# Layer 1 of a two-layer deformable convolution: three gathered taps and six interpolated ones instead of four and five

## The chip, the cores and the metric

The kernel runs on the eight cores of one Trainium2 chip. Each core computes a quarter of one of two images. The metric is the time on the device of the slowest core, in microseconds (us); the median of three runs of the kernel before is 211.46 us (211.39 to 211.78). The profile is that of the slowest core of one execution.

A core has five engines that run their own queues and wait for each other by semaphores. TensorE (PE) multiplies matrices into the PSUM banks, and it also transposes, by a product with an identity matrix; loads of its weights are listed as PEld. VectorE (DVE) and ScalarE (ACT) work elementwise on SBUF and PSUM. GpSimd (POOL) here issues the indirect DMAs, which fetch rows of a table by a list of row numbers. SyncE (SP) issues the plain DMAs.

## The reference

Two layers follow each other on x (2 images, 32 channels, 64 x 64 pixels), each added to its input after a normalisation over groups of one channel:

```
x = x + _L0_conv_ref(_gn(x), ...)
x = x + _L1_conv_ref(_gn(x), ...)
```

Layer 0 samples the image at four learned places a pixel, weighs the samples by a softmax, projects, normalises over the batch and applies gelu. Layer 1, which is changed here, is a modulated deformable 3 x 3 convolution. For each pixel and each of nine taps a convolution gives an offset in two directions and a gate. The tap's value is the bilinear mean of the four pixels around the shifted place, times the gate, and the nine values go through a 3 x 3 convolution:

```
offset = _conv2d(x, w_p, b_p, padding=1)
m = jax.nn.sigmoid(_conv2d(x, w_m, b_m, padding=1))
...
x_off = g_lt[:, None] * gather(q_lt_x, q_lt_y) + g_rb[:, None] * gather(q_rb_x, q_rb_y) + g_lb[:, None] * gather(q_lt_x, q_rb_y) + g_rt[:, None] * gather(q_rb_x, q_lt_y)
x_off = x_off * jnp.transpose(m, (0, 2, 3, 1))[:, None]
...
return _conv2d(x_off, w_conv, None, stride=KS, padding=0)
```

## The kernel before, in words

A core's quarter of layer 1 is 1024 pixels: two groups (`NG1`) of four tiles (`TT`), each tile 128 pixels, one pixel a partition. The tiles run through one loop, 0 to 3 in group 0, then 4 to 7 in group 1.

Of the nine taps of a pixel the first four (`GT`) are gathered. The normalised image is first written to DRAM as a table, whose row holds the four corner pixels of a place with their 32 channels, 128 numbers. The rows of the table are made chunk by chunk: TensorE transposes (`make_rows`), ACT copies the even chunks and VectorE the odd ones (`copy_row`), SP sends them (`send_rows`, `send_last_rows`). POOL waits for the whole table, and then `fetch1` issues one indirect DMA for each tap of each tile. Ahead of each tile's gathers it waits until those of the tile before have landed:

```
if t or g:
    pool.wait_ge(arrived[1 + g][t - 1] if t else arrived[g][TT - 1], 16 * GT)
gather(table1, GT, g, t, arrived[1 + g][t], got1[g])
```

The wait on `used` in the same function is satisfied from the start of the program, and that on `index` needs the row numbers of the group, which VectorE makes (`indices`). When a tile's gathers have landed VectorE multiplies them by the corner weights (`weigh_corners`, L1494), and TensorE transposes and sums the four corners (`turn_samples`, L1073).

The other five taps are interpolated without a gather. `spread_columns` and `column_weights` (ACT, an Abs at L698 and a Relu at L700) make for each pixel and tap a row of weights over the 64 columns of an image line. `interpolate` (L1050) multiplies these on TensorE with the lines around the pixel, which gives a value for each of eleven possible lines (`WROWS`), two taps (a pair) in one PSUM bank pair; there are two such bank pairs, used in turn. `weigh_rows` on VectorE multiplies by the weights of the eleven lines (L1368), and adds the upper lines to the lower ones (L1375, L1378). `turn_samples` then transposes and sums what is left (L1063, L1066), ahead of the corners of the same tile. Taps 4 to 7 are two pairs in each tile. Tap 8 is alone, so the tap 8 of an even tile and of the odd tile behind it make one pair, which is done with the even tile (`pairs_of`: three pairs in an even tile, two in an odd one).

VectorE's order for each tile is: the corner product of tile t, then the multiplies and adds of tile t + 1; in group 0 the places and weights of group 1 are made in between (`second_places`). TensorE's order for tile t is: the first two pairs of tile t + 1, with pieces of other work between them, `turn_samples` of tile t, then the third pair of tile t + 1 where there is one. At the end ACT copies the turned samples (L685), TensorE multiplies them by the weights of the convolution and adds x (`convolve_samples`, L1089), ACT copies the result (L692) and SP stores it. All these orders are written out by hand.

## Time and profile before

| what | us |
|---|---|
| median of three runs | 211.46 |
| the profiled execution | 213.28 |
| its span, core 0 | 211.5 |
| spans of the other cores | 206.5 to 209.7 |
| PE busy | 158.6 |
| DVE busy | 140.5 |
| ACT busy | 45.3 |
| POOL busy | 39.0 |
| first gather of layer 1 starts | 146.95 |
| last corner product starts | 203.07 |

Of the profile we need the last third: layer 1 from the making of its table on. The busy shares of the engines are means over the whole program and tell little of this part. In a line of the timeline or of the chain of waits the first number is the start in us from the start of the span, the second the duration; in square brackets stands the idle time of the engine ahead of the instruction and what ended it. "[0.30 <-issue]" is time in which the engine waited for nothing that the profile shows. L numbers are lines of the kernel. A tile is named after its buffer, so "win" stands for several tensors of layer 1 that lie in the same memory. In the rows of matmuls the count is twice that of the program's matmuls where 32-bit data is passed through twice.

### The profile page before, as it was taken

How to read it: one execution, taken by the hardware profiler on the slowest of the kernel's cores; microseconds unless marked ns; L12 is line 12 of the kernel's file. 1: busy time of each engine (PE TensorE's matmuls, PEld its weight loads, DVE VectorE, ACT ScalarE, POOL GpSimd, SP SyncE). 2: the span in 40 equal slices, each digit the busy share in tenths (PEclk: the TensorE clock that was granted, in tenths of full speed). 3: DMA queues.
4: the chain of work that ended last, by engine and by line, in shares of the span. 5: the costliest groups of instructions: out<-in, count | busy, mean ns of one | idle time of the engine just before them, and what ended most of it. 6: DMA issues, size and time to landing. Idle time of an engine off the chain costs nothing.

```text
span 211.5 us, 3120 instructions; the slowest of 8 cores (206.5 to 211.5 us)
## 1 busy us (share of the span) xinstructions
PE 158.6 (75%) x1263; PEld 100.2 (47%) x1263; DVE 140.5 (66%) x236; ACT 45.3 (21%) x94; POOL 39.0 (18%) x42
## 2 busy tenths in 40 slices
PE   7157976769999499958996589988478477649742
PEld 2032365547669357758794244863223333324531
DVE  0326999999889967999973652769075666626510
ACT  2004513211153112610213502541204000000100
POOL 2010000300000000000000110002665556556610
PEclk9757699988999979996999956999969976985965
DMA  5999999920000000000000000282101111111100
GB/s 119 258 320 329 331 322 325 337 105 0 0 3 0 0 0 5 4 0 3 0 3 2 0 0 0 62 262 98 50 25 37 37 50 28 37 37 50 43 26 22
DMA packets 7356, 17.60 MB, mean 83 GB/s; under 512 B 962, under 2 KB 3990, under 8 KB 7208
## 3 DMA queue, kind: packets, MB, share of 16 engines
q1 hardware_dynamic: 6024, 14.89, 21.9%
q0 software_dynamic: 1024, 2.10, 3.7%
q10 hardware_dynamic: 288, 0.35, 0.7%
q8 instruction: 12, 0.20, 0.4%
q14 instruction: 8, 0.07, 0.1%
HBM read 15.00 MB, written 2.33 MB: 82 GB/s over the span
## 4 chain that ended last, share of the span: by engine, by line
PE 32%; DVE 26%; DMA 13%; POOL 13%; issue 10%; ACT 2%; SPq 2%; POOLq 1%; DVEq 0%
PE ps_x L923 15%; DVE wprod L1477 12%; POOL got L522 7%; DMA xc<-in_conv_x 6%; POOL win L522 6%; PE ps_pair L887 4%; DMA win<-table,idx 4%; DVE vprod L1452 3%; DMA got<-table,idx 3%; DVE vprod L1457 2%; PE ps_later L786 1%; DMA table<-xc 1%; PE ps_raw L1089 1%; PE ps_raw L1024 1%; DVE stats L1512 1%
## 5 line engine op out<-in xcount | busy, mean ns | idle before, releaser
L923 PE MATMUL ps_x<-early,wprod 128*128 128x128 f32 (+1 forms) x448 | 57.6, 287 | 12.7 <-DVE wprod L1477 12.7
L923 PEld LDWEIGHTS ps_x<-early,wprod 128*128 128x128 f32 (+1 forms) x448 | 51.0, 141 | 22.8 <-issue 11.3
L1477 DVE TENSOR_TENSOR wprod<-win,wwgt 128x1600 f32<-128x1600 f32 x32 | 57.2, 1818 | 0.2
L516 POOL TENSOR_TENSOR aff<-mv,power 128x1 f32<-128x1 f32 x4 | 3.7, 936 | 117.7 <-DVE mv L1220 117.7
L522 POOL DMA_INDIRECT got<-table,idx x16 | 17.2, 1075 | 32.7 <-DMA table<-xc 23.6
L632 ACT ACTIVATE ysumT<-ps_x 128x512 f32<-128x512 f32 x16 | 9.5, 596 | 55.1 <-PE ps_x L923 55.1
L1073 PE MATMUL ps_x<-early,prod 128*128 128x128 f32 x32 | 7.1, 362 | 16.9 <-DVE prod L1494 16.9
L522 POOL DMA_INDIRECT win<-table,idx x16 | 16.7, 1043 | 11.5 <-DMA win<-table,idx 5.5
L887 PE MATMUL ps_pair<-xc,wscaled 128*32 128x512 f32 (+1 forms) x96 | 15.5, 752 | 1.2 <-DMA xc<-in_conv_x 1.2
L1073 PEld LDWEIGHTS ps_x<-early,prod 128*128 128x128 f32 x32 | 4.5, 175 | 18.6 <-DVE prod L1494 18.6
L1050 PE MATMUL ps_later<-win 64*64 64x352 f32 x80 | 11.0, 630 | 1.1 <-DVE vprod L1368 0.5
L1050 PE MATMUL ps_pair<-win 64*64 64x352 f32 x80 | 10.1, 579 | 1.7 <-DVE vprod L1368 0.9
L1494 DVE TENSOR_TENSOR prod<-got,wgt 128x512 f32<-128x512 f32 x4 | 2.8, 692 | 12.1 <-DMA got<-table,idx 12.1
L1494 DVE TENSOR_TENSOR prod<-win,wgt 128x512 f32<-128x512 f32 x4 | 2.8, 693 | 10.4 <-DMA win<-table,idx 10.4
L1512 DVE BATCH_NORM_STATS2 stats<-raw_ahead 128x6 f32<-128x512 f32 x6 | 3.9, 686 | 6.6 <-DMA raw_ahead<-in_x 6.6
L1063 PE MATMUL ps_x<-early,vprod 128*128 128x128 f32 x48 | 7.0, 282 | 1.3 <-issue 0.8
L1063 PEld LDWEIGHTS ps_x<-early,vprod 128*128 128x128 f32 x48 | 5.1, 141 | 5.9 <-issue 4.1
L685 ACT ACTIVATE xc<-ps_x 128x384 f32<-128x384 f32 x4 | 2.0, 491 | 26.0 <-PE ps_x L1073 26.0
L1368 DVE TENSOR_TENSOR vprod<-ps_pair,rhat 128x704 f32<-128x704 f32 x8 | 7.1, 883 | 0.0
L1368 DVE TENSOR_TENSOR vprod<-ps_later,rhat 128x704 f32<-128x704 f32 x8 | 7.1, 883 | 0.0
L1452 DVE TENSOR_TENSOR vprod<-vprod 128x1600 f32<-128x1600 f32 (+1 forms) x4 | 6.9, 1716 | 0.0
L1375 DVE TENSOR_TENSOR vprod<-vprod 128x640 f32<-128x640 f32 x8 | 6.6, 830 | 0.3
(179 smaller groups left out, 191.6 us busy)
## 6 DMA issues: line engine op xcount, KB each, us to landing
win<-in_win_x SPq DMA_DIRECT2D x6, 640.0 KB, 17.6
xc<-in_conv_x SPq DMA_DIRECT2D x1, 2112.0 KB, 19.5
win<-in_win_x SPq DMA_DIRECT2D x6, 320.0 KB, 19.0
table<-xc SPq DMA_DIRECT2D x3, 468.0 KB
xc<-in_conv_x SPq DMA_DIRECT2D x1, 1280.0 KB, 11.7
later<-in_later SPq DMA_DIRECT2D x2, 614.0 KB, 22.7
xc<-in_conv_x SPq DMA_DIRECT2D x1, 768.0 KB, 15.2
table<-xc SPq DMA_DIRECT2D x1, 702.0 KB
```

The costliest lines, as they stand in the source:

```text
L522: pool.indirect_dma_start(into[t][:, s * P:(s + 1) * P], None, tab, bass.IndirectOffsetOnAxis(ap=idx[:, slot, k:k + 1], axis=0),).then_inc ...
L632: nc.scalar.activation(ysumT[:, c % SUMS, :], sum_bank[c % 2], ACT.Copy).then_inc(ysumT_copied, 1)
L887: last = nc.tensor.matmul(conv_bank[m][32 * j:32 * (j + 1), i0 * P:i1 * P], wscaled[0:P, b, dy, :], rows, start=(dy == 0), stop=(dy == 2))
L923: last = nc.tensor.matmul(sum_bank[c % 2][0:m, t * P:(t + 1) * P], wprod[r % WPRODS][:, at + a:at + a + m], idn[:], start=(q == 0), stop=( ...
L1050: nc.tensor.matmul(ps_dense[n % 2][W * r:W * (r + 1), h * GPIX:h * GPIX + WROWS * C], chat[g % 2][W * h:W * (h + 1), pair, slot * P + W * ...
L1063: nc.tensor.matmul(bank[:, P:2 * P], vprod[:, t % 2, r, :], idn[:], start=(r == 0), stop=(r == HALF - 1), is_transpose=True)
L1073: last = nc.tensor.matmul(bank[:, 0:P], prod[:, t % 2, q * P:(q + 1) * P], idn[:], start=(q == 0), stop=(q == CORNERS - 1), is_transpose=True)
L1368: nc.vector.tensor_tensor(dst, ps_dense[pair_number(0, t, pair) % 2][:].rearrange("p (d n) -> p d n", d=2)[:, :, 0:WROWS * C].rearrange("p ...
L1375: nc.vector.tensor_tensor(vprod[:, t % 2, 0:half, :], vprod[:, t % 2, 0:half, :], vprod[:, t % 2, HALF:WROWS, :], ALU.add).then_inc(v_adde ...
L1452: made["hats"] = mark(nc.vector.tensor_tensor(square, side[:, N:2 * N, :].unsqueeze(3).broadcast_to([P, N, SIDE, SIDE]), side[:, 0:N, :].u ...
L1477: nc.vector.tensor_tensor(wprod[r % WPRODS].rearrange("p (k n c) -> p k n c", k=PAIR, c=C), taps, wwgt[:, m % 2, w:w + PAIR * WIN].rearran ...
L1512: return nc.vector.bn_stats(stats[:, h, :], raw[:, b, h * GPIX:(h + 1) * GPIX])
```

## The change

Three taps are gathered and six are interpolated, so each tile has three pairs of its own (taps 3 and 4, 5 and 6, 7 and 8), and `pairs_of` goes. With that:

- POOL issues three gathers for a tile instead of four; the wait for the tile before stays.
- The third spread, with its Abs and Relu, covers 512 columns (four tiles) instead of 256 (two pairs of tiles).
- `vlast` holds, for each of two tiles in turn, eleven lines of two taps, and its add runs in each tile over 5 lines x 64 = 320 elements, where it ran in every second tile over 192.
- `turn_samples` sums `vlast` with three transpositions instead of two, and the corners as 96 rows instead of 128.
- The corner product has 384 elements instead of 512.
- The convolution has a third weight block (`wd2`), and the constants that are loaded grow by 32 columns.

```
-GT = 4
+GT = 3
+S0 = 4
 DT = 9 - GT
 BLOCKS1 = 3
-PAIRS = 10
-SPREADS = 3
+PAIRS_A_TILE = DT // 2
+PAIRS = TT * PAIRS_A_TILE
+SPREADS = PAIRS_A_TILE
...
-        vlast = sb("vlast", [P, 2, WROWS, C])
+        vlast = sb("vlast", [P, 2, WROWS, 2 * C])
...
-                    N = GPIX if k < 2 else GPIX // 2
-                    nc.scalar.activation(chat[u][:, k, 0:N], ps_raw[:, 0:N], ACT.Abs).then_inc(chat_abs, 1)
+                    nc.scalar.activation(chat[u][:, k, :], ps_raw, ACT.Abs).then_inc(chat_abs, 1)
...
-                    if k < 2:
-                        last = nc.tensor.matmul(ps_raw[:, :], spr[:, k, :], conv_out[g % 2][:], start=True, stop=True)
-                    else:
-
-                        for h in range(2):
-                            last = nc.tensor.matmul(
-                                ps_raw[W * h:W * (h + 1), 0:2 * P], spr[:, k, W * h:W * (h + 1)],
-                                conv_out[g % 2][:].rearrange("p (a t n) -> p a t n", t=2, n=P)[:, :, h, :],
-                                start=True, stop=True)
+                    last = nc.tensor.matmul(ps_raw[:, :], spr[:, k, :], conv_out[g % 2][:], start=True, stop=True)
...
-                            at, tap, slot = (t + h, 8, t // 2) if pair == 2 else (t, GT + 2 * pair + h, t)
-                            top = QROWS + g * GROWS + 2 * at + r + tap // 3 - 1 - REACH1
+                            tap = GT + 2 * pair + h
+                            top = QROWS + g * GROWS + 2 * t + r + tap // 3 - 1 - REACH1
...
-                        after = pairs_of(t + 1) if tile + 1 < NG1 * TT else range(0)
+                        after = range(PAIRS_A_TILE) if tile + 1 < NG1 * TT else range(0)
...
-                for pair in pairs_of(t):
-                    if not (first and t < 2):
-                        if pair == 0:
-                            dve.wait_ge(v_turned, tile - 1)
-                        elif pair == 2:
-                            dve.wait_ge(v_turned, tile)
+                if not (first and t < 2):
+                    dve.wait_ge(v_turned, tile - 1)
+                for pair in range(PAIRS_A_TILE):
...
-                nc.vector.tensor_tensor(vprod[:, t % 2, 0:half, :], vprod[:, t % 2, 0:half, :],
-                                        vprod[:, t % 2, HALF:WROWS, :], ALU.add).then_inc(v_added, 1)
-                if t % 2 == 0:
-                    nc.vector.tensor_tensor(vlast[:, :, 0:WROWS - KEPT, :], vlast[:, :, 0:WROWS - KEPT, :],
-                                            vlast[:, :, KEPT:WROWS, :], ALU.add).then_inc(v_added, 1)
+                for rows in (vprod, vlast):
+                    nc.vector.tensor_tensor(rows[:, t % 2, 0:half, :], rows[:, t % 2, 0:half, :],
+                                            rows[:, t % 2, HALF:WROWS, :], ALU.add).then_inc(v_added, 1)
```

The first place is VectorE in group 1, from the corner product of tile 4 to that of tile 5, in the kernel before (`prod` is the corner product, the two `off` rows are a check of the offsets):

```order
L1494 TENSOR_TENSOR prod<-win,wgt 128x4x4x32
L1677 TENSOR_REDUCE off_top<-ps_raw 1x1
L1679 TENSOR_SCALAR off_flag<-off_top 1x1
L1368 TENSOR_TENSOR vprod<-ps_later,rhat 128x2x11x32
L1368 TENSOR_TENSOR vprod<-ps_pair,rhat 128x2x11x32
L1375 TENSOR_TENSOR vprod<-vprod 128x640
L1494 TENSOR_TENSOR prod<-win,wgt 128x4x4x32
```

The same stretch of VectorE in the changed kernel:

```order
L1472 TENSOR_TENSOR prod<-win,wgt 128x3x4x32
L1655 TENSOR_REDUCE off_top<-ps_raw 1x1
L1657 TENSOR_SCALAR off_flag<-off_top 1x1
L1348 TENSOR_TENSOR vprod<-ps_later,rhat 128x2x11x32
L1348 TENSOR_TENSOR vprod<-ps_pair,rhat 128x2x11x32
L1348 TENSOR_TENSOR vlast<-ps_later,rhat 128x2x11x32
L1356 TENSOR_TENSOR vprod<-vprod 128x640
L1356 TENSOR_TENSOR vlast<-vlast 128x320
L1472 TENSOR_TENSOR prod<-win,wgt 128x3x4x32
```

Tile 5 is an odd tile: a multiply of a third pair and its add have come in, and the corner product has three taps instead of four.

The second place is TensorE around the same point, from the corners of tile 4 to those of tile 5, before (the rows into `ps_x` from `vprod`, `vlast` and `prod` are `turn_samples`, those into `ps_later` and `ps_pair` from `win` are pairs, that into `ps_o` is a part of the convolution of group 0):

```order
L1073 MATMUL ps_x<-early,prod 128x128 x4
L1050 MATMUL ps_later<-win 64x352 x4
L1089 MATMUL ps_o<-win,later 32x128 x8
L1050 MATMUL ps_pair<-win 64x352 x4
L1063 MATMUL ps_x<-early,vprod 128x128 x6
L1066 MATMUL ps_x<-early,vlast 128x128 x2
L1073 MATMUL ps_x<-early,prod 128x128 x4
```

The same stretch of TensorE in the changed kernel:

```order
L1056 MATMUL ps_x<-early,prod 96x128 x4
L1034 MATMUL ps_later<-win 64x352 x4
L1034 MATMUL ps_pair<-win 64x352 x4
L1072 MATMUL ps_o<-win,later 32x128 x8
L1034 MATMUL ps_later<-win 64x352 x4
L1047 MATMUL ps_x<-early,vprod 128x128 x6
L1050 MATMUL ps_x<-early,vlast 128x128 x3
L1056 MATMUL ps_x<-early,prod 96x128 x4
```

The third pair of tile 5 stands right behind the corners of tile 4, ahead of the first pair of tile 6, and `vlast` is turned in three steps.

The third place is ACT ahead of the gathers, where it makes the third spread's weights (rows into `win`) between copies of table rows (rows into `xc`), before:

```order
L675 ACTIVATE mod<-coord 128x36
L587 ACTIVATE xc<-ps_pair 128x4x4x32
L698 ACTIVATE win<-ps_raw 128x256
L700 ACTIVATE win<-win 128x256
L587 ACTIVATE xc<-ps_x 128x4x4x32
L587 ACTIVATE xc<-ps_pair 128x4x4x32
```

The same stretch of ACT in the changed kernel:

```order
L668 ACTIVATE mod<-coord 128x36
L580 ACTIVATE xc<-ps_pair 128x4x4x32
L690 ACTIVATE win<-ps_raw 128x512
L692 ACTIVATE win<-win 128x512
L580 ACTIVATE xc<-ps_x 128x4x4x32
L580 ACTIVATE xc<-ps_pair 128x4x4x32
```

The order is the same, and the two instructions on the spread are twice as wide.

## Rows read from the trace of the kernel before

**Rows 1.** Chain of waits, layer 1: start us, us, what.
```profile
146.95 1.15 POOL got L522
...
183.84 0.94 POOL win L522
...
185.08 1.30 POOL win L522
...
186.69 2.58 DMA win<-table,idx
...
189.53 1.35 POOL win L522
...
203.07 0.70 DVE prod L1494
...
207.67 0.28 ACT ysumT L692
```

**Rows 2.** Timeline of DVE beside those gathers: start, us, instruction, [idle before].
```profile
183.82 0.88 DVE L1368 TENSOR_TENSOR vprod<-ps_pair,rhat 128x704 f32<-128x704 f32 x1
...
184.74 0.82 DVE L1375 TENSOR_TENSOR vprod<-vprod 128x640 f32<-128x640 f32 x1
...
189.36 0.69 DVE L1494 TENSOR_TENSOR prod<-win,wgt 128x512 f32<-128x512 f32 x1 [3.80 <-DMA win<-table,idx]
```

**Rows 3.** Waits (total us, times, longest), and one group of instructions (busy, mean ns).
```profile
DVE prod L1494 <- DMA got<-table,idx: 12.1, 4, 5.4
DVE prod L1494 <- DMA win<-table,idx: 10.4, 4, 3.8
...
L1378 DVE TENSOR_TENSOR vlast<-vlast 128x192 f32<-128x192 f32 x4 | 1.4, 351 | 0.0
```

**Rows 4.** Timeline, the third pair of tile 2 and of tile 4.
```profile
163.22 0.89 DVE L1368 TENSOR_TENSOR vlast<-ps_later,rhat 128x704 f32<-128x704 f32 x1 [0.29 <-PE ps_later L1050]
...
174.97 0.69 DVE L1494 TENSOR_TENSOR prod<-got,wgt 128x512 f32<-128x512 f32 x1 [2.37 <-DMA got<-table,idx]
...
175.72 1.12 PE L1073 MATMUL ps_x<-early,prod 128*128 128x128 f32 x4 [2.58 <-DVE prod L1494]
...
178.44 0.89 DVE L1368 TENSOR_TENSOR vlast<-ps_pair,rhat 128x704 f32<-128x704 f32 x1 [1.17 <-PE ps_pair L1050]
```

**Rows 5.** Timeline ahead of the gathers: second and third spread.
```profile
135.16 1.02 PE L1024 MATMUL ps_raw<-conv_out,later 128*128 128x512 f32 x2
...
136.22 0.60 ACT L698 ACTIVATE win<-ps_raw 128x512 f32<-128x512 f32 x1 [0.73 <-PE ps_raw L1024]
...
137.74 0.60 PE L1028 MATMUL ps_raw<-conv_out,later 128*64 128x256 f32 x4
...
138.38 0.39 ACT L698 ACTIVATE win<-ps_raw 128x256 f32<-128x256 f32 x1 [0.30 <-PE ps_raw L1028]
...
139.98 0.60 ACT L587 ACTIVATE xc<-ps_pair 128x512 f32<-128x512 f32 x1 [0.28 <-PE ps_pair L770]
```

**Rows 6.** Timeline of the tail and its like; then stretches: busy times, granted clock, DMA.
```profile
182.76 0.66 PE L1073 MATMUL ps_x<-early,prod 128*128 128x128 f32 x4 [1.12 <-DVE prod L1494]
...
196.99 0.60 PE L1073 MATMUL ps_x<-early,prod 128*128 128x128 f32 x4
...
197.52 0.85 PE L1089 MATMUL ps_raw<-xc,later 128*32 128x128 f32 x12
...
203.82 1.11 PE L1073 MATMUL ps_x<-early,prod 128*128 128x128 f32 x4 [3.34 <-DVE prod L1494]
...
204.97 0.49 ACT L685 ACTIVATE xc<-ps_x 128x384 f32<-128x384 f32 x1 [6.68 <-PE ps_x L1073]
...
175.70:178.40 2.70, 2.68 (x16) 1.51 (x20) 1.56 (x2) 0.49 (x1) 2.09 (x3) 0.50 0.11 30
182.70:184.80 2.10, 1.50 (x16) 0.72 (x20) 2.03 (x6) 0.49 (x1) 1.77 (x2) 1.00 0.10 31
...
203.80:207.70 3.90, 3.82 (x20) 2.69 (x20) 0.00 (x0) 0.52 (x2) 0.00 (x0) 0.50 0.03 8
```

More of the change, by code:

```diff
@@ L98 @@
 MIDDLE = dict(fold_proj=P, rooms=2 * 2 * MOST, lows=2 * 2 * MOST)
-LATER = dict(conv_w1=4 * 32, above=P, grid0=12, conv_fold=27, rows=NG * TT, rows1=NG1 * TT, sel=SLOTS * C, grid1=27, grid2=27, w4=9 * C, steps1=WROWS, frame=REGION * WP, spread=SPREADS * P, wd0=C, wd=C,
+LATER = dict(conv_w1=4 * 32, above=P, grid0=12, conv_fold=27, rows=NG * TT, rows1=NG1 * TT, sel=SLOTS * C, grid1=27, grid2=27, w4=9 * C, steps1=WROWS, frame=REGION * WP, spread=SPREADS * P, wd0=C, wd=C, wd2=C,
              gamma=1, beta=1, bias1=1, inner=1)
@@ L216, in build @@
         wwgt = sb("wwgt", [P, 2, MOST * WIN])
-        prod = sb("prod", [P, 2, GT * P])
+        prod = sb("prod", [P, 2, S0 * P])
         columns_of = win_all[:, 0:TT * 9 * P + SPREADS * GPIX]
@@ L237, in build @@
         xcol = columns_of[:, 0:XROWS * C]
-        got1 = [got, [columns_of[:, XROWS * C + t * GT * P:XROWS * C + (t + 1) * GT * P] for t in range(TT)]]
+        got1 = [[got_all[:, t, 0:GT * P] for t in range(TT)], [columns_of[:, XROWS * C + t * GT * P:XROWS * C + (t + 1) * GT * P] for t in range(TT)]]
         fin = ysumT[:, 0:NG1, 0:P]
@@ L357, in build @@
         AGAIN = [(b, 2 * q + h) for b in range(B) for h in range(2) for q in range(Q)]
-        def pairs_of(t):
-            return range(3 if t % 2 == 0 else 2)
         def pair_number(g, t, pair):
-            return g * PAIRS + sum(len(pairs_of(k)) for k in range(t)) + pair
-        def pairs_done(g, t):
-            return pair_number(g, t, len(pairs_of(t)))
+            return g * PAIRS + t * PAIRS_A_TILE + pair
         def additions_done(g, t):
-            return 6 * g + sum(2 - k % 2 for k in range(t + 1))
+            return 2 * (g * TT + t + 1)
         def is_near(eng):
@@ L696, in column_weights @@
                     act.wait_ge(spread_mm, SPREADS * g + k + 1)
-                    N = GPIX if k < 2 else GPIX // 2
-                    nc.scalar.activation(chat[u][:, k, 0:N], ps_raw[:, 0:N], ACT.Abs).then_inc(chat_abs, 1)
+                    nc.scalar.activation(chat[u][:, k, :], ps_raw, ACT.Abs).then_inc(chat_abs, 1)
                     act.wait_ge(chat_abs, SPREADS * g + k + 1)
-                    nc.scalar.activation(chat[u][:, k, 0:N], chat[u][:, k, 0:N], ACT.Relu, bias=1.0,
+                    nc.scalar.activation(chat[u][:, k, :], chat[u][:, k, :], ACT.Relu, bias=1.0,
                                          scale=-1.0).then_inc(chat_in, 1)
@@ L1047, in interpolate @@
                         for h in range(2):
[L1048 to L1049 removed]
+                            tap = GT + 2 * pair + h
+                            top = QROWS + g * GROWS + 2 * t + r + tap // 3 - 1 - REACH1
                             nc.tensor.matmul(ps_dense[n % 2][W * r:W * (r + 1), h * GPIX:h * GPIX + WROWS * C],
[L1051 removed]
+                                             chat[g % 2][W * h:W * (h + 1), pair, t * P + W * r:t * P + W * (r + 1)],
                                              xcol[W * h:W * (h + 1), top * C:(top + WROWS) * C],
@@ L1064, in turn_samples @@
                                          stop=(r == HALF - 1), is_transpose=True)
-                    for a in range(0, KEPT, CORNERS):
+                    for r in range(0, HALF, 2):
                         last = nc.tensor.matmul(bank[:, 2 * P:3 * P],
-                                                vlast[:, t % 2, a:a + CORNERS, :].rearrange("p w c -> p (w c)"), idn[:],
-                                                start=(a == 0),
-                                                stop=(a + CORNERS == KEPT), is_transpose=True)
+                                                vlast[:, t % 2, r:r + 2, :].rearrange("p w n -> p (w n)"), idn[:],
+                                                start=(r == 0), stop=(r == HALF - 2), is_transpose=True)
                     last.then_inc(v_turned, 1)
@@ L1072, in turn_samples @@
                     for q in range(CORNERS):
-                        last = nc.tensor.matmul(bank[:, 0:P], prod[:, t % 2, q * P:(q + 1) * P], idn[:], start=(q == 0),
+                        last = nc.tensor.matmul(bank[0:GT * C, 0:P], prod[:, t % 2, q * GT * C:(q + 1) * GT * C], idn[:], start=(q == 0),
                                                 stop=(q == CORNERS - 1), is_transpose=True)
@@ L1779, in _lay_out @@
         for h in range(2):
-            tap, q = min(GT + 2 * k + h, 8), slice(W * h, W * (h + 1))
+            tap, q = GT + 2 * k + h, slice(W * h, W * (h + 1))
             spread[9 + tap:CONV1:32, k, q] = 1.0
@@ L1807, in _lay_out @@
                  grid1=grid1, grid2=grid2, rows=rows, rows1=rows1, sel=sel, rooms=rooms, lows=rooms - (H - 1), steps=np.broadcast_to(steps, (P, SIDE)), steps1=steps1, frame=frame,
-                 spread=spread, conv_fold=conv_fold, w4=w4, wd0=wd0, wd=wd,
+                 spread=spread, conv_fold=conv_fold, w4=w4, wd0=wd0, wd=wd, wd2=wd2,
                  gamma=around(f["L0_conv_bn_gamma"]), beta=around(f["L0_conv_bn_beta"]),
```

23 lines of the change are left out of this document (11 added, 12 removed).

## The prediction

> **What bounds the kernel now.** I read the chain of waits first, from the end backwards. From 146.95 us, the first gather of layer 1, to 203.07, when VectorE (DVE) weighs the last tile's gathers, the chain never leaves GpSimd (POOL) and its DMAs [rows 1]. The rows of tile 5 show one link: a gather starts 1.24 us after the one before it (183.84, 185.08), the last one takes 2.58 us to land, 0.26 us later the next tile begins (189.53), because the queue waits for the whole tile ahead of it. Eight tiles take 203.07 - 146.95 = 56.1 us, 7.0 each. Behind them stands a tail of 4.6 us up to the copy of the result (207.67) and the store.
>
> Second, the waits of VectorE by releaser: it sat idle 12.1 + 10.4 us ahead of its eight corner products, always for a gather [rows 3]. The first took 5.4 us, so tiles 1 to 7 have 17.1 us of slack: VectorE and TensorE are not the bound here, but this is all the room there is for more interpolation.
>
> Third, the timeline, for what a third pair costs and at which clock of TensorE [rows 4, 6], and for the stretch ahead of the first gather [rows 5].
>
> **The change part by part.** The sum is made on the profiled execution: 213.28 us, of which 211.5 is the span; the median of the runs shown is 211.46, 1.82 less. I work out a difference in the profiled execution and take it off the median.
>
> *Eight gathers fewer, 32 to 24.* Each is worth one start-to-start step, 1.24 us [rows 1]. The wait for the tile ahead stays, but it is counted from the last gather's start, so it neither grows nor shrinks: -8 x 1.24 = -9.9 us. The queue waits for nothing of VectorE in this loop: its slots were free from the start, and each group's row numbers are made early (those of group 1 soon after tile 0's corner product). So a late VectorE doesn't slow the gathers; it only counts at the last tile.
>
> *A wider third spread ahead of the table.* In before the third spread and its Abs and Relu cover 256 columns, now 512. TensorE's part was 0.60 us and a full one takes 1.02, so ScalarE (ACT) gets its input 0.42 us later [rows 5]. Its Abs grows from 0.39 to 0.60, and I take the same 0.21 for the Relu: together 0.84 us. Behind them ACT copies the last two table rows, and it waited 0.30 us ahead of the Abs (that wait stays) and 0.28 us ahead of the last copy, which covers 0.28: 0.84 - 0.28 = 0.56. The last copy releases the last rows of the table, and those release the first gather, so +0.56 us; bounds 0.42 (only TensorE's part) and 0.84 (no cover).
>
> *A third pair in every tile.* Before, every second tile had one: the ninth tap of two tiles made up that pair. Now tiles 1, 3, 5 and 7 get one more: a multiply of 0.89, a wait for TensorE ahead of it, and an add. The add of 320 elements lies between those of 192 (0.35) and 640 (0.82): 0.48 us [rows 2, 3]. The wait was 0.29 us where TensorE ran at 2.4 GHz and 1.17 where it ran at 1.2 [rows 4]. That is 1.66 to 2.54 us for each of four, 6.6 to 10.2. In tiles 2, 4 and 6 the add grows by 0.13: +0.4. The corner product falls from 512 to 384 elements; at the same slope that is 0.69 to 0.56 (bounds 0.52, in proportion, and 0.69), -0.9 over seven. The sum is 6.1 to 9.7 us. The shorter gathers take 7 x 1.24 = 8.7 of the slack. What is left of 17.1 is +2.3 us at 2.4 GHz, -1.3 at 1.2. Group 0 also has VectorE's work on group 1's places in it, so I expect VectorE to fall behind by 1 to 2 us there, without cost, and to catch up in group 1. I take 0 at the last tile; bounds 0 and +1.3. TensorE's ninth transposition of a tile and the 96-row matrices of the corner part lie in its idle time.
>
> *VectorE against the gathers.* The first gather of a tile takes 1.35 us, and the others 0.94, where it starts beside the corner product (189.53 beside 189.36), whose operands both lie in SBUF; 185.08 took 1.30 beside the add at 184.74; 183.84 took 0.94 beside a multiply that reads PSUM [rows 1, 2]. So such an instruction holds a gather until it ends. The product is shorter by 0.13, and I take that for four tiles in which VectorE is on time: -0.5 us. Where VectorE is on time the adds come after the product, two multiplies, the wait and a third, 0.56 + 0.88 + 0.88 + 0.29 + 0.89 = 3.5 us behind the tile's start, when its three gathers are out; where VectorE is late they can meet one. Bounds -1.2 (late products hold nothing) and +1.0 (every third gather of 24 waits 0.35 where before about one in three did for a shorter time).
> The Trainium skill has this in "SBUF — State Buffer", section "Who interferes with whom": a tensor_tensor with two SBUF inputs shares a read interface with GpSimd, and the later of the two blocks; it also infers that the making of descriptors is not held by it. The first agrees with the row of 1.30 us, with the inference it differs. By the inference this term would be 0 and the forecast 0.5 us higher.
>
> *The tail.* In before TensorE had idled 3.34 us ahead of the last four transpositions, and the tail ran at 0.50 of the clock, 1.2 GHz: 1.11 us for the four, and from 203.07 to 207.67 in all 4.60 [rows 1, 6]. After an idle time of 1.12 us the same four ran at 1.00 (2.4 GHz, the stretch from 182.7), and at 196.99 they took 0.60, twelve matmuls of the output 0.85 [rows 6]. Now the tile before the last hands over a third pair too: its adds end 3.5 + 0.82 + 0.48 = 4.8 us after its own product began, and nine transpositions at 0.15 (four took 0.60) bring TensorE to 6.15; the last product, 7.0 - 1.24 = 5.8 us after that one, hands over at 6.4. TensorE idles 0.2 us there instead of 3.34. That is nearest to the row after 1.12 us, so I take the fast clock: product and hand-over 0.62, transpositions 0.60, ACT's copy 0.49 with 0.10 of hand-overs, eight matmuls 8/12 x 0.85 = 0.57, 0.04: 2.42 instead of 4.60, -2.2 us. Bounds -2.2 and -0.1 (the product alone).
>
> Sum: -9.9 + 0.56 - 0.5 - 2.2 = -12.04 us; 211.46 - 12.04 = 199.4 us.
>
> **The rivals.**
> *A, the cold tail.* Everything else holds, but TensorE's clock is at 1.2 GHz when the last tile comes, on at least the slowest of eight cores. For it: after 2.58 and 3.34 us of idle time it was there. Against it: the new waits are under half of that. 199.4 + 2.1 = 201.5 us.
> *B, the interpolation becomes the bound.* TensorE stays at 1.2 GHz through layer 1, each third pair costs 2.54 us, and VectorE is 1.3 us late at the last tile, with the cold tail: 201.5 + 1.3 = 202.8 us. For it: in the stretch from 175.7 the clock was 0.50 [rows 6]. Against it: that followed 2.58 us of idle time [rows 4], which the shorter tiles take away.
> *C, slower than before.* The hand-over of the third pair sits in TensorE's order behind the transpositions of the corner product, and these behind the sums that wait for the last add: one circle through both engines per tile. If it is longer than a tile's gathers, its length counts. The last product would come later than before once VectorE is 9.9 - 0.56 = 9.3 us late, so once the added work passes 17.1 - 8.7 + 9.3 = 17.7 us; with the small terms of +0.4 and -0.9 that is 4.6 us for each of the four new pairs. The dearest row gives 2.54. At 5.2 us a pair it would be 2.4 us beyond that point, 214 us.
> *D, the gathers don't get shorter.* If the landing were paced by the rows fetched and not by the issue, the tile would keep its 7.0 us and only the front's cost would be left: 212.0 us. Against it: in the stretches of these tiles the DMA engines are busy 10 to 11% [rows 6], and a gather that was issued late (185.08) was not made up for by the next.
>
> **How the numbers follow.** Forecast 0.53 (own range 198.3 to 200.6: -0.8 with all of the hold's bound and the front at 0.42; +1.2 with holds at their upper bound), A 0.22, B 0.2, C 0.03, D 0.02. The range is 198.2 to 203.2 us: it takes in A and B with 0.4 us, and leaves out C, D and the far ends. A and B are faster than before as well, so faster by over 0.2% (0.4 us, about what a measurement of this kernel can tell from no change) has 0.95, slower 0.04 (C and most of D), within it 0.01.
>
> **What would show it.** Right: 24 gathers on POOL, starts 1.24 us apart, tiles of 5.6 to 5.8 us; the first gather half a microsecond later against the third spread; the last corner product some 9.9 us earlier; VectorE with a few us of idle time left ahead of its eight products, none or little in tiles 1 to 4; the clock at 1.00 behind the last product and some 2.4 us from there to the copy. Wrong: if VectorE doesn't wait at all ahead of the last product, the loop of the two engines is the bound (B, C); if the tail has a clock of 0.50, A; if the tiles' pitch stays near 7 us, D; if many gathers take 1.2 us and more, the hold was mis-sized.

## The result, and the profile after

The median falls from 211.62 us (211.39 to 211.79) to 198.23 us (197.76 to 198.70): a ratio of 0.9365, with an interval of 0.9335 to 0.9394. On the 211.46 us of the forecast that is 198.0 us, 1.4 less than I forecast and 0.2 below the lower end of my range. The profiled execution took 198.70 us, its span on the slowest core, now core 6, 196.9 us; the other cores took 194.7 to 196.4.

Layer 1 on the eight cores of the two profiled executions, in us, beside the forecast. The way to the first gather is counted from VectorE's instruction that makes `pos`; a hold is what a gather takes beyond the 0.945 of an undisturbed one.

| stretch | before | after | difference | forecast |
|---|---|---|---|---|
| `pos` to the first gather, median | 12.24 | 12.52 | +0.28 | +0.56 |
| first gather to last corner product, mean | 56.73 | 44.80 | -11.93 | -10.4 |
| of it: eight gathers fewer, 8 x 1.23 | | | -9.86 | -9.9 |
| of it: sum of the holds | 3.70 | 1.69 | -2.01 | -0.5 |
| of it: landings and the rest | | | -0.06 | 0 |
| last corner product to copy of the result, median | 4.55 | 2.94 | -1.61 | -2.2 |
| sum | | | -13.3 | -12.04 |

A step from gather to gather is 1.25 us on the even cores and 1.22 on the odd ones, 1.23 on the mean. The -0.06 is a small sum of larger parts: the landing between tiles 6 and 7 is 0.4 us shorter, the last landing 0.2 us longer, and neither was forecast.

The chain of waits of core 6 is the counterpart of [rows 1]; columns are the start, the duration and what it was.

```profile
145.69 0.69 POOL got L515
...
178.65 1.21 POOL win L515
...
180.16 0.94 POOL win L515
...
181.41 0.94 POOL win L515
...
187.20 2.69 DMA win<-table,idx
...
189.99 0.57 DVE prod L1472
...
190.61 0.64 PE ps_x L1056 x4
191.25 1.66 PE ps_raw L1072 x16
...
192.93 0.28 ACT ysumT L685
```

It still stays on GpSimd and its gathers from the first gather to the last product, with a step of 1.25 us inside a tile and 2.7 us to land. VectorE's waits ahead of the corner products, on the same core, are the counterpart of [rows 3] (total us, times, longest).

```profile
DVE prod L1472 <- DMA win<-table,idx: 3.0, 3, 1.3
DVE prod L1472 <- DMA got<-table,idx: 2.7, 1, 2.7
```

The 22.5 us of before are 5.7, and the three waits in group 1 are 1.3 us at most. In tiles 1 to 4 VectorE does not wait for a gather: it is late, as forecast, and is on time again from tile 5. The timeline of VectorE and GpSimd from the product of tile 4 to the first gather of tile 6 is the counterpart of [rows 2].

```profile
172.99 0.56 DVE L1472 TENSOR_TENSOR prod<-win,wgt 128x384 f32<-128x384 f32 x1
...
173.15 1.21 POOL L515 DMA_INDIRECT win<-table,idx  x1 [1.80 <-DMA win<-table,idx]
...
175.91 0.94 POOL L515 DMA_INDIRECT win<-table,idx  x1 [0.30 <-issue]
...
176.69 0.82 DVE L1356 TENSOR_TENSOR vprod<-vprod 128x640 f32<-128x640 f32 x1
...
177.43 0.48 DVE L1356 TENSOR_TENSOR vlast<-vlast 128x320 f32<-128x320 f32 x1
...
178.49 0.56 DVE L1472 TENSOR_TENSOR prod<-win,wgt 128x384 f32<-128x384 f32 x1 [0.57 <-DMA win<-table,idx]
...
178.65 1.21 POOL L515 DMA_INDIRECT win<-table,idx  x1 [1.80 <-DMA win<-table,idx]
```

A first gather now takes 1.21 us beside a product of 0.56 (before 1.35 beside 0.69). The third gather (175.91) starts 0.78 us ahead of the first add and takes 0.94: nothing holds it. Three stretches of core 6 are the counterpart of the stretches of [rows 6]. Behind the length of the stretch stand the busy times of TensorE, its weight loads, VectorE, ScalarE and GpSimd with their instructions in brackets; the last three numbers are TensorE's granted clock, the busy share of the DMA engines and GB/s.

```profile
173.00:175.40 2.40, 2.24 (x21) 1.60 (x21) 2.37 (x6) 0.49 (x1) 1.94 (x2) 1.00 0.10 27
178.40:180.60 2.20, 2.04 (x20) 1.14 (x17) 2.11 (x3) 0.49 (x1) 1.64 (x2) 1.00 0.02 6
...
190.00:192.90 2.90, 2.36 (x21) 1.83 (x20) 0.55 (x1) 0.49 (x1) 0.00 (x0) 1.00 0.01 3
```

The clock is at 1.00, 2.4 GHz, in the tail too (before 0.50); only core 0 of the eight kept a cold tail, of 4.27 us. The way to the first gather is the counterpart of [rows 5]: third spread, Abs, last table copy, first gather.

```profile
137.09 1.12 PE L1015 MATMUL ps_raw<-conv_out,later 128*128 128x512 f32 x2
...
138.25 0.60 ACT L690 ACTIVATE win<-ps_raw 128x512 f32<-128x512 f32 x1 [0.92 <-PE ps_raw L1015]
...
139.89 0.59 ACT L580 ACTIVATE xc<-ps_pair 128x512 f32<-128x512 f32 x1
...
145.69 1.13 POOL L515 DMA_INDIRECT got<-table,idx  x1 [23.08 <-DMA table<-xc]
```

### The profile page after: what moved, and what is told of

It reads as the page before. It is cut to its first block, busy times and chain, and to the rows that moved or that the text cites. A ratio compares the mean times of both kernels' runs of the same rounds, so it can differ in the third digit from the quotient of the medians.

```text
span 196.9 us, 3188 instructions; the slowest of 8 cores (194.7 to 196.9 us)
## 1 busy us (share of the span) xinstructions
PE 154.6 (79%) x1298; PEld 98.7 (50%) x1299; DVE 144.9 (74%) x244; ACT 45.9 (23%) x94; POOL 29.2 (15%) x34
## 4 chain that ended last, share of the span: by engine, by line
PE 33%; DVE 28%; DMA 13%; issue 10%; POOL 9%; ACT 3%; SPq 2%; POOLq 0%; DVEq 0%
PE ps_x L915 16%; DVE wprod L1455 13%; DMA xc<-in_conv_x 6%; POOL got L515 5%; POOL win L515 4%; PE ps_pair L879 4%; DMA win<-table,idx 4%; DVE vprod L1430 3%; DMA got<-table,idx 3%; DVE vprod L1435 2%; PE ps_raw L1015 2%; PE ps_later L778 2%; DVE stats L1490 1%; PE ps_raw L793 1%; DVE wwgt L1441 1%
## 5 line engine op out<-in xcount | busy, mean ns | idle before, releaser
L515 POOL DMA_INDIRECT got<-table,idx x12 | 12.0, 998 | 30.9 <-DMA table<-xc 23.1
L515 POOL DMA_INDIRECT win<-table,idx x12 | 12.1, 1009 | 10.5 <-DMA win<-table,idx 5.7
L1034 PE MATMUL ps_later<-win 64*64 64x352 f32 x96 | 9.8, 477 | 0.7 <-DVE vprod L1348 0.5
L1056 PE MATMUL ps_x<-early,prod 128*96 128x128 f32 x32 | 5.1, 281 | 4.1 <-DVE prod L1472 4.1
L1015 PE MATMUL ps_raw<-conv_out,later 128*128 128x512 f32 x12 | 7.3, 691 | 0.0
L1034 PEld LDWEIGHTS ps_pair<-win 64*64 64x64 f32 x96 | 2.5, 131 | 8.6 <-DVE vprod L1348 3.9
L614 ACT ACTIVATE vprod<-vprod,early 128x128 f32<-128x128 f32 (+1 forms) x20 | 6.7, 496 | 0.3
```

What stands on the lines that cost most here:

```text
L515: pool.indirect_dma_start(into[t][:, s * P:(s + 1) * P], None, tab, bass.IndirectOffsetOnAxis(ap=idx[:, slot, k:k + 1], axis=0),).then_inc ...
L614: nc.scalar.activation(hat[:, 0:2 * n, s], rel[:, 0:2 * n], ACT.Abs, bias=step[:, SIDE - 1 - s:SIDE - s]).then_inc(hat_abs, 1)
L1015: last = nc.tensor.matmul(ps_raw[:, :], spr[:, k, :], conv_out[g % 2][:], start=True, stop=True)
L1034: nc.tensor.matmul(ps_dense[n % 2][W * r:W * (r + 1), h * GPIX:h * GPIX + WROWS * C], chat[g % 2][W * h:W * (h + 1), pair, t * P + W * r:t ...
```

## The experiments

The profile of a single execution has the means and medians named below over its eight cores; times and ratios are against the kernel before in the same comparison. The loop is the way from the first gather to the last corner product, the tail the way from there to the copy of the result. Theory and rival are the two outcomes that were written down ahead of each run.

**Three gathers alone.** In the kernel before one gather of each tile is left out, and with it the fourth tap's part of the result, so the corner product is as short as in the change; the interpolation stays as it was.

```
-for s in range(S):
+for s in range(3 if S == GT and tab is table1 else S):
...
```

> The kernel before with three gathers a tile and the corner part on three taps (tap 3 is left out of the result); its interpolation, five taps in two or three pairs, stays. Theory (the gain is the eight gathers, plus gathers that VectorE holds for a shorter time, and the third pairs cost nothing): gathers -9.9 us, holds from 3.7 us in all to 2 to 2.5, so 199.8 us with the tail at 1.2 GHz and 198.2 with it at 2.4; loop from the first gather to the last corner product 44.5 to 45.5 us. Rival (the third pairs, which make VectorE late, are what took the holds away): holds stay at 3 us or more, loop 46 us or more, 200.5 us or more.

199.89 us, ratio 0.9456 (0.9405 to 0.9507). The loop is 44.74 us against 44.80 in the changed kernel. So the added third pairs make the loop no longer, and the gathers alone give its gain. The holds are 2.2 us, 0.5 of them on gathers that are not the first of a tile (changed kernel: 0.20). The tail stays at 4.13.

That the two loops are equal hides two differences. The changed kernel has 0.5 us less of holds, and a landing between tiles 6 and 7 that is 0.6 us longer (3.4 us on the mean against 2.8, for a reason that the run with more instructions below shows). So 1.5 us of the 2.0 that the holds lost come with the gathers alone, and the rest only with the third pairs. The clearest case is the third gather of tile 5, here on core 0:

```profile
175.23 0.83 DVE L1377 TENSOR_TENSOR vprod<-vprod 128x640 f32<-128x640 f32 x1
175.58 1.29 POOL L522 DMA_INDIRECT win<-table,idx  x1 [0.30 <-issue]
```

It starts 0.26 to 0.35 us into an add and takes 1.29 us and more on all eight cores. In the changed kernel the third pair's multiply moves this add back, as the timeline of core 6 above shows, and the gather takes 0.94 to 0.95 on every core.

**A fourth gather put back.** The changed kernel issues an unused fourth gather in each tile and waits for it.

```
...
+pool.indirect_dma_start(unused[:], None, table1, bass.IndirectOffsetOnAxis(ap=idx[:, g, t * GT:t * GT + 1], axis=0)).then_inc(arrived[1 + g][t], 16)
...
```

> The changed kernel with a fourth gather in each tile, whose data nothing reads, and the same waits on it. Theory (only the number of gathers makes the pitch of the tiles; six pairs of taps lie in VectorE's and TensorE's slack): +9.9 us for eight gathers and 0 to 1 us of holds, 208.1 to 209.1 us, which is 2.5 to 3.5 us under the kernel before, from shorter products and the tail, less 0.5 at the front; the pitch of the tiles is 6.8 to 6.9 us. Rival (the third pairs lengthen the loop by themselves): 210.5 us or more.

210.32 us, ratio 0.9909 (0.9875 to 0.9944): 12 us more than the changed kernel, where the steps alone give 10, so the rival's number is the nearer one. Its mechanism is not: with all the third pairs and four gathers the loop is 55.40 us, 1.3 shorter than before and 10.6 longer than in the changed kernel. Holds are 2.9 us: those of gathers behind the first of a tile rise from 0.20 to 1.17, nearly all of it on the fourth gather, which starts beside VectorE's adds. The tail is cold again on five cores (median 4.44), 0.8 us more on the mean of eight. So in this kernel a gather costs more than its step.

**The product behind a gather.** In the kernel before, the corner product also waits for a count that GpSimd gives just ahead of the next tile's first gather.

```
+pool.sem_inc(going, 1)
 gather(table1, GT, g, t, arrived[1 + g][t], got1[g])
...
+dve.wait_ge(going, g * TT + t + 1)
```

> The kernel before, and each corner product but the last waits until GpSimd is about to issue the first gather of the next tile, so that the gather starts ahead of the product instead of 0.16 us behind it. Theory (the product, with both operands in SBUF, holds that gather): the first gathers of tiles take 0.95 instead of 1.35 us, seven times 0.4, so -2.8 us, 208.7 us; if the product still comes first in some tiles, less. Rival (a gather that follows a wait is longer by itself): they stay at 1.35 us, 211.5 us.

212.6 us, ratio 1.0033 (0.9993 to 1.0073). It fits neither, and the edit did not do what it should: in the trace the product still started ahead of the gather, 0.15 us after the count, and the gather began 0.60 us after the product. The recorded holds fell from 3.7 to 1.1 us, but the step from a tile's last gather to the next tile's first one rose from 3.06 to 3.51 us. A gather that starts 0.60 us behind the product and takes 0.95 ends no earlier than one that starts 0.17 us behind it and takes 1.35, so nothing was gained; the run does not tell theory from rival.

**A product with one operand in PSUM.** This is the clean form of the same question, on the kernel before.

```
+by = ps_o[:, 0:4 * GT] if 1 <= g * TT + t <= TT else wgt[:, u, 4 * GT * t:4 * GT * (t + 1)]
...
```

> The kernel before; the corner products of tiles 1 to 4 take their second operand from a PSUM bank that nobody writes meanwhile, instead of the corner weights in SBUF (these weights are left out there). They are the products that run beside the first gathers of tiles 2 to 5; those of tiles 1, 6 and 7 stay as they are. Theory (a gather that starts beside an instruction with two SBUF operands is held until that ends): the first gathers of tiles 2 to 5 take 0.94 us instead of 1.35, those of tiles 1, 6 and 7 1.35 as before, and the loop gets 4 x 0.4 = 1.6 us shorter. Rival (a first gather is longer by itself, behind a wait): 1.35 in all seven.

The time is unchanged, 211.76 us, ratio 0.9983 (0.9949 to 1.0017), but the steps inside the tiles show the theory right. Core 0, the products of tiles 4 and 5 with the gathers that start beside them:

```profile
179.87 0.69 DVE L1495 TENSOR_TENSOR prod<-win,ps_o 128x512 f32<-128x512 f32 x1 [1.55 <-DMA win<-table,idx]
180.03 0.94 POOL L522 DMA_INDIRECT win<-table,idx  x1 [1.90 <-DMA win<-table,idx]
...
186.36 0.69 DVE L1495 TENSOR_TENSOR prod<-win,wgt 128x512 f32<-128x512 f32 x1 [2.96 <-DMA win<-table,idx]
186.53 1.34 POOL L522 DMA_INDIRECT win<-table,idx  x1 [1.81 <-DMA win<-table,idx]
```

Beside a product of the same 0.69 us the gather takes 0.94 where one operand is in PSUM, and 1.34 where both are in SBUF. None of the 23 gathers that started 0.1 to 0.4 us into a product with PSUM was held, on eight cores, and all 24 of the others were. The holds of first gathers fell from 2.34 to 1.19 us, and the steps inside the tiles by 1.15. Of that 0.4 us went to later landings (below); the loop is 0.8 us shorter on the mean of the cores, which the time of the slowest core does not show.

**A second product.** In the kernel before, an unused second product runs behind each corner product.

```
+nc.vector.tensor_tensor(spare..., got1[g][t]..., wgt..., ALU.mult)
```

> The kernel before, with a second, unused corner product of 512 elements behind each corner product (0.7 us of VectorE, both operands in SBUF). Theory (a gather's start is held until the products beside it end): the first gather of tiles 1 to 7 takes about 2.0 us instead of 1.35, the loop from the first gather to the last product grows by 7 x 0.6 to 0.7 = 4.2 to 4.9 us, the time is near 216. Rival (the first gather behind a wait is longer by itself, or gets in between two products): 1.35 us stays, 211 to 212.5.

215.24 us, ratio 1.0184 (1.013 to 1.0237). The time is nearer to the theory's, the mechanism half the rival's. Core 2:

```profile
182.33 0.69 DVE L1495 TENSOR_TENSOR prod<-win,wgt 128x512 f32<-128x512 f32 x1 [2.21 <-DMA win<-table,idx]
182.49 1.35 POOL L523 DMA_INDIRECT win<-table,idx  x1 [1.82 <-DMA win<-table,idx]
182.94 0.69 DVE L1500 TENSOR_TENSOR spare<-win,wgt 128x512 f32<-128x512 f32 x1
...
193.33 0.82 DVE L1376 TENSOR_TENSOR vprod<-vprod 128x640 f32<-128x640 f32 x1
...
193.54 1.44 POOL L523 DMA_INDIRECT win<-table,idx  x1 [0.30 <-issue]
```

The first gather is held by the product beside which it starts, gets in before the second one, and still takes 1.35. The time is lost further on: VectorE's adds come later and now meet the last gather (193.54, 1.44 us). Holds on gathers other than the first rose from 1.06 to 3.27 us, the loop by 2.6.

**A warm tail.** In the kernel before, twelve unused matmuls run ahead of the last four transpositions.

```
+if tile == NG1 * TT - 1:
+    keep_warm(12, ps_pair[:, 0:GPIX])
```

> The kernel before, with twelve unused matmuls on TensorE between the sums of the last tile's interpolated taps and the transpositions of its corners, where it idled 3.3 us. Theory (the tail is shorter where TensorE's clock is at 2.4 GHz when the last product comes): from the last product to the copy of the result 2.9 to 3.1 us instead of 4.6, so -1.6 us, 209.9 us. Rival (the tail got shorter by the change's smaller work): 4.5 us and 211.5 us, or later where the unused matmuls are in the way.

210.78 us, ratio 0.9951 (0.992 to 0.9981). The tail is 3.08 us on all eight cores (before 4.55), as on core 6:

```profile
199.69 2.54 PE L777 MATMUL ps_pair<-idle 128*128 128x512 bf16 x11
201.46 0.69 DVE L1496 TENSOR_TENSOR prod<-win,wgt 128x512 f32<-128x512 f32 x1 [3.67 <-DMA win<-table,idx]
...
202.21 0.66 PE L1075 MATMUL ps_x<-early,prod 128*128 128x128 f32 x4
...
204.55 0.28 ACT L692 ACTIVATE ysumT<-ps_raw 128x128 f32<-128x128 f32 x1 [1.15 <-PE ps_raw L1091]
```

TensorE is busy until the last product, the transpositions take 0.66 us (before 1.11), and the tail is within 0.14 of the changed kernel's, about what the shorter product saves (0.13). So the tail's gain is the clock's. The time falls by 1.0 us, less than the tail's 1.5; where the rest went is not shown.

**Tile 6's output matmuls ahead of the last transpositions**, in the changed kernel, to find what the forecast of 2.42 us left out.

```
+if g == NG1 - 1 and t == 3:
+    convolve_samples(g, ps_raw, range(BLOCKS1 + 1), range(t - 1, t))
 turn_samples(tile)
...
```

> The changed kernel; TensorE makes the eight output matmuls of tile 6 ahead of the transpositions of tile 7, where it is idle, and not behind them. Theory (they are the part of the tail that the forecast left out): from the last product to the copy of the result 2.94 us become 2.4 to 2.5, the time falls by 0.4 to 0.5 us. Rival (the tail is set by ScalarE's copy and what is behind it, or the transpositions come later by as much): 2.9 us stay.

198.5 us, and the tail is 2.93 us on every core: the rival. Core 1:

```profile
190.61 0.64 PE L1056 MATMUL ps_x<-early,prod 128*96 128x128 f32 x4 [0.50 <-DVE prod L1474]
191.29 0.49 ACT L678 ACTIVATE xc<-ps_x 128x384 f32<-128x384 f32 x1 [5.02 <-PE ps_x L1056]
...
191.83 0.84 PE L1072 MATMUL ps_raw<-xc,later 96*32 96x128 f32 x6 [0.58 <-ACT xc L678]
...
192.51 0.38 PE L1072 MATMUL ps_raw<-raw_ahead,later 128*32 128x128 f32 x2
192.93 0.28 ACT L685 ACTIVATE ysumT<-ps_raw 128x128 f32<-128x128 f32 x1 [1.15 <-PE ps_raw L1072]
```

Tile 6's matmuls had lain beside ScalarE's copy all along. The rest is tile 7's own eight: from 191.83 to the copy at 192.93 they take 1.10 us, where I had counted 0.57 and 0.04.

**More instructions ahead of layer 1.** In the kernel before the landing between tiles 6 and 7 is late on cores 3 to 7 (4.2 to 4.7 us from gather to gather, elsewhere mostly 2.7). Core 3, GpSimd, and the DMA queues from 189.5 to 193 us (packets, MB, share of the 16 engines):

```profile
188.76 0.95 POOL L522 DMA_INDIRECT win<-table,idx  x1 [0.27 <-issue]
193.24 1.34 POOL L522 DMA_INDIRECT win<-table,idx  x1 [3.52 <-DMA win<-table,idx]
```

```profile
q0 software_dynamic: 40, 0.07, 6.8%
q8 instruction: 1, 0.02, 2.5%
```

The edit moves no work, only the point at which TensorE's next instructions are fetched.

```
-keep_warm(WARM[0], ps_x[0])
+keep_warm(WARM[0] // 2, ps_x[0])
+for _ in range(23):
+    nc.tensor.matmul(ps_x[0][:, 0:W], idle[:, 0:P], idle[:, 0:W], start=True, stop=True)
```

> The kernel before, with five of the ten unused matmuls of 512 columns ahead of the normalisation of layer 1 replaced by 23 of 64 columns: TensorE has 18 matmuls more ahead of layer 1 and no more work. In the trace of before the landing between tiles 6 and 7 takes 4.2 to 4.7 us on cores 3 to 7, instead of 2.7, and in each of these a packet of 16 KB of the first instruction queue is under way. Theory (that packet holds up the gather): TensorE's next instructions are fetched some 2.3 us earlier, beside gathers that are still being issued, and the landing between tiles 6 and 7 falls to 2.7 to 2.9 us; the time is 0 to 1.5 us less, as far as these cores are the slowest. Rival (it belongs to tile 6): 4.2 to 4.7 us stay there whenever the packet comes.

211.83 us, ratio 0.9979 (0.994 to 1.0019). The packet now begins ahead of tile 6's last gather on every core, and the landing falls to 2.7 to 3.0 us, and 3.5 on core 7, where the last gather itself was held; core 3:

```profile
189.50 0.95 POOL L522 DMA_INDIRECT win<-table,idx  x1 [0.27 <-issue]
192.22 1.34 POOL L522 DMA_INDIRECT win<-table,idx  x1 [1.77 <-DMA win<-table,idx]
```

So the packet makes the landing late. The time does not show it: core 0, the slowest of the profiled execution before, had no late landing. In the changed kernel a packet lies beside the same landing on all eight cores, but begins earlier, 0.2 to 1.5 us behind the start of the last gather (before 1.3 to 2.4 on seven cores), and the landing takes 3.4 us on the mean where it took 4.0 (0.2 of this is a hold of the last gather, counted above). So 0.4 us of the change's gain comes from where the packet falls, and no term of the forecast has it. The Trainium skill says in "Runtime: NRT & Kernel Launch", section "Instruction fetch mechanics", that instructions are refilled in blocks of 16 KiB and that crossing a block's end is mostly hidden. The size agrees with the packet; the landing of 4.48 us on core 3 instead of 2.7 shows a cost that falls on another engine's gather.

**No pause.** The changed kernel without GpSimd's wait for the tile ahead, which stays in the change.

```
-if t or g:
-    pool.wait_ge(arrived[1 + g][t - 1] if t else arrived[g][TT - 1], 16 * GT)
```

> The changed kernel without GpSimd's wait for the tile ahead: 24 gathers in a row. Theory (three gathers, their landing and the held first gather are what a tile costs from tile 4 on; without the pause it is the loop of VectorE and TensorE): gathers come every 1.25 us, 3.75 a tile, VectorE is never idle ahead of a product from tile 2 on, tiles of 4.5 to 5.0 us, the last product about 3 us earlier, time 194.5 to 196. Rival (gathers that are out together land later, or are held by VectorE's work throughout): 197.5 to 200.

217.38 us (215.67 to 218.84). In the profiled execution cores 4 to 7 do what the theory says (spans of 191.8 to 194.6, a loop of 41.4 to 41.9 us); cores 0 to 3 take 210.0 to 215.2, and the other five runs have the same two groups. Core 0:

```profile
161.46 0.82 PE L1032 MATMUL ps_pair<-win 64*64 64x352 f32 x8
...
163.30 0.82 PE L1032 MATMUL ps_later<-win 64*64 64x352 f32 x8 [1.02 <-DVE vprod L1346]
...
164.40 0.63 ACT L690 ACTIVATE win<-win 128x512 f32<-128x512 f32 x1
...
174.04 0.95 POOL L515 DMA_INDIRECT win<-table,idx  x1 [0.30 <-issue]
177.80 0.49 ACT L676 ACTIVATE win<-ps_x 128x384 f32<-128x384 f32 x1 [12.77 <-remote]
178.64 0.89 DVE L1346 TENSOR_TENSOR vlast<-ps_pair,rhat 128x704 f32<-128x704 f32 x1 [15.39 <-remote]
```

Neither theory has this. On core 0 TensorE, VectorE and ScalarE stand still until the last gather has been issued and has had some 2.8 us more to land; on cores 1 to 3 the long stretches, up to 18 us, lie partly earlier, and the last ones end 2 to 6 us behind the issue of the last gather. The trace names no releaser ("remote"), but it has the time of the count that ScalarE waits for: the transpositions that give it end at 161.53 by the trace's model, and the count comes at 177.78. On core 4 such a count follows within 0.02 us. From 168 to 174 us core 0, then core 4:

```profile
168.00:174.00 6.00, 0.00 (x0) 0.00 (x0) 0.00 (x0) 0.00 (x0) 4.52 (x5) 0.50 0.21 55
```

```profile
168.00:174.00 6.00, 5.29 (x50) 2.57 (x50) 5.71 (x10) 0.95 (x2) 4.65 (x5) 1.00 0.20 55
```

**A pause in every second tile**, in the changed kernel.

```
-if t or g:
+if t % 2 == 0 and (t or g):
```

> The changed kernel with GpSimd's wait for the tile ahead in every second tile only: six gathers in a row. Theory (six gathers and a landing take about 9.2 us for two tiles, less than VectorE's 5 us a tile; the landing that VectorE waits for is hidden): VectorE never idle ahead of a product from tile 2 on, loop of 41.5 to 42.5 us as in cores 4 to 7 without any pause, time 195 to 196. Rival (TensorE, VectorE and ScalarE stand still beside a long row of gathers, as in cores 0 to 3 without any pause): some cores with an idle time of 5 us and more, time over 199.

203.75 us, ratio 0.9545 (0.9468 to 0.9621): the rival. Five cores take 190.7 to 195.6 us (changed kernel 194.7 to 196.9), but cores 4, 5 and 7 take 200.2 to 201.3, and VectorE of core 4 stands idle for 4.93 us. So the pause in each tile, which looks like pure loss in the chain (GpSimd idles 1.80 us there instead of 0.30), is worth its price in this kernel: without it the undisturbed cores gain 3 us of loop, but the time grows by 19 us, and by 5.5 where every second pause stays. What stops the engines was not found.

**The table's last rows first**, in the changed kernel.

```
-column_weights(0, 0, 2)
 copy_row(6)
 copy_row(8)
+column_weights(0, 0, 2)
...
+make_rows([6, 7, 8])
 spread_columns(0, 2)
-make_rows([6, 7, 8])
```

> The changed kernel with the last rows of the table turned and copied ahead of the third spread. Theory (the spread stands in the path to the first gather, at 0.5 us for its widening and about 1.0 in all): first gather 1.0 to 1.2 us earlier, time 196.8 to 197.4. Rival (the table's transport or VectorE's copies of the odd rows set the first gather, or the first product is late instead): less than 0.3 us, 198.

197.50 us (197.28 to 199.09), ratio 0.936 (0.9302 to 0.9418): not told apart from the changed kernel. The last copy comes 1.1 us earlier behind `pos` on every core. But the way from `pos` to the first gather falls only on the odd cores, from 12.55 to 11.8 us, and rises on the even ones from 12.5 to 12.8 by the median. On core 0 the first gather follows the last copy 7.47 us later instead of 5.85: there something behind the copy decides, and the transport of the rows is what lies there. That also sizes the front in the change itself: before, even cores took 12.5 to 13.1 us and odd ones 12.0; after, all take 12.4 to 12.6. My +0.56 is right for the odd cores only.

**Both last edits together**, rows first and more instructions, in the changed kernel.

> The changed kernel with two edits that were made alone before: the last table rows ahead of the third spread, and five of the ten unused matmuls ahead of layer 1 replaced by 23 short ones. Theory: the first takes 0.7 us off the way to the first gather on the odd cores and nothing on the even ones, the second moves the packets of instructions away from the landings between tiles 6 and 7 (3.4 us on the mean of the cores, 2.7 without); together 0 to 0.9 us, as the slowest core is an even or an odd one: 197.3 to 198.2. Rival (packets come beside another landing, and the way of the table's rows on the even cores decides): no less than 198.2.

200.55 us, ratio 0.9409 (0.9357 to 0.9462). It is beyond the rival's number: the packets now lie beside the landing between tiles 3 and 4 (3.8 to 4.5 us on six cores, 3.2 to 3.4 in the changed kernel), and that between tiles 6 and 7 is 2.7 to 2.9 everywhere. The late landing goes where the packet goes. The loop is 0.7 us longer by the median (45.34), and cores 0 and 2 have a cold tail of 4.3 us; the rest of the 2.3 us is not explained. No variant that I ran is faster than the changed kernel beyond its interval.

## Why the prediction was right and where it was wrong

*The gathers: right.* 24 of them, 1.25 us apart, eight steps of it off the loop. A fourth gather put back brings 10.6 us of loop back.

*The third pairs: right.* No cost at the last tile, VectorE late in tiles 1 to 4 and on time again from tile 5; with three gathers and no added pairs the loop is as long. What I missed is that they also help: the third multiply moves the adds out of the third gather's way. So B and C fall, and so does D: the pitch of the tiles is 5.2 to 5.8 us on core 6, and 6.4 at most on any core.

*VectorE against the gathers: the step that failed.* I took -0.5 us, with bounds of -1.2 and +1.0; it measured -2.0. The mechanism holds (the PSUM product), its counts were wrong in two places. The first gathers gave -1.15, not -0.5. I had counted a gain of 0.13 us in four tiles; in five tiles (1, 2, 5, 6 and 7) it was 0.12 to 0.17, 0.7 us together. In tile 3 VectorE is late, the gather starts with the product or ahead of it on seven cores, and the whole hold of 0.4 us is gone; tile 4's first gather was not held before either. The rest, 0.1, is the first gather of all. The other gathers gave -0.86, where I had bounded them on the dear side alone, at +1.0. With four gathers in a tile a late one often started beside the adds. With three gathers and a third pair, the third is running when the adds begin, and a gather is only held by what runs when it starts. In before, each of the 64 gathers that started 0.1 to 0.4 us into a product or an add took over 1.0 us, and one of the 20 that started 0.7 to 1.0 us ahead of an add; in the changed kernel none of 20. My own sum had the adds 3.5 us behind the tile's start; I should have set that against the third gather's start at 2.8. Two bounds of the forecast were also added up wrongly: by its own terms the lower end is 198.6, not 198.3, and the upper end 1.5 above the forecast, not 1.2.

*The tail: right in mechanism, mis-sized.* The clock came back: TensorE idled 0.53 us ahead of the last transpositions of core 6, not 3.34, and the term is -1.6 us instead of -2.2. I had priced the last eight matmuls by twelve that ran in a stretch (0.07 us each); they took 0.11 each and the last one's own time comes on top, 1.10 us instead of 0.61. A, the cold tail, was seen on one core of eight, not the slowest.

*The front: half.* +0.28 at the median for +0.56. The copies did come later, by 0.67 us on every core, a little more than I took. The step that failed is that the last copy releases the first gather: before, the gather came 6.1 us behind it on the odd cores and 6.5 to 7.1 on the even ones, after 5.8 to 5.9 on all. So the odd cores lost 0.55 us and the even ones gained 0 to 0.65. What held the even cores back before is not shown.

The three misses are -1.5, +0.6 and -0.3 us, together -1.2, which is the distance from the forecast sum of -12.04 to the measured stretches. The second partly cancels the first: with the tail as forecast the time would have been another 0.6 us below the range.

## What to carry to other kernels

When an instruction is taken out of a queue that is paced by its issue, count the holds that go with it: set the starts of those that remain against the neighbours that can block them, one by one, before bounding the term on one side. Price a short run of matmuls at the end of a chain by its last one's whole duration, not by the rate of a long run. A pause in a chain may protect other engines: take it away in an experiment before calling it a loss.

## What the runs showed of the hardware

- A gather that starts beside a VectorE instruction with both operands in SBUF takes 1.34 us instead of 0.94, and 0.94 with one of them in PSUM. The Trainium skill, in "SBUF — State Buffer", section "Who interferes with whom", says that such an instruction contends with a GpSimd instruction that reads SBUF, and infers that the making of descriptors is not held by it. The rows agree with the first. A gather also reads its row numbers (`idx`) from SBUF, so they do not tell whether the reading or the making is held, and the inference, which the prediction took to differ, stays open.
- The hold ends with the instruction beside which the gather starts: with a second product right behind the first the gather still takes 1.35 us, and none of the 20 gathers of the changed kernel that were running 0.7 to 1.0 us when an add began was longer.
- A packet of 16 KB of instructions beside a gather's landing makes it late, by up to 1.8 us (4.48 us on core 3 of before instead of 2.7), and adding 18 matmuls far ahead moves it.
- Beside twenty-four gathers without a pause three engines of four cores stood still, on core 0 for 13 to 15 us at a stretch; with six without a pause VectorE of core 4 still stood for 4.93 us. On core 0 ScalarE waits for a count of TensorE that comes 16 us behind the modelled end of its transpositions; the cause stays open.
